# First attention of a two-layer decoder: queries and keys projected once, staged by ScalarE, halves of heads swapped by DMA

**Profiler page.** How to read it: one execution, slowest core, us unless ns; L and a number is a source line. 1 busy time by engine, 2 the same in 40 slices (tenths; PEclk the granted TensorE clock), 3 DMA queues, 4 the chain that set the end, 5 groups by cost and what they waited for, 6 DMA issues and landing times. The chain is left out here.

```text
span 2346.5 us, 90647 instructions
## 1 busy us (share of the span) xinstructions
PE 2092.1 (89%) x39947; PEld 1474.4 (63%) x39947; DVE 1504.3 (64%) x3187; ACT 1109.2 (47%) x1883; POOL 686.4 (29%) x731
## 2 busy tenths in 40 slices
PE   5999999889986688778999999999999997997998
PEld 3566666556543576226878777888878873466446
DVE  7878787456657734777777777777777764344214
ACT  2233334556666766674444544544444533234324
POOL 4656564022213100203333333333333332000000
PEclk8999999999998999989999999999999997976998
DMA  4000000000000000100000000000000001002001
GB/s 92 2 2 2 3 2 3 5 1 0 0 3 12 0 2 5 26 1 3 4 4 4 4 5 4 4 4 4 4 4 4 4 4 50 0 1 72 1 0 36
DMA packets 36492, 22.62 MB, mean 10 GB/s; under 512 B 16809, under 2 KB 32113, under 8 KB 36146
## 3 DMA queue, kind: packets, MB, share of 16 engines
q1 hardware_dynamic: 36146, 17.38, 2.9%
HBM read 15.28 MB, written 2.10 MB: 7 GB/s over the span
## 5 line engine op out<-in xcount | busy, mean ns | idle before, releaser
L1793 PEld LDWEIGHTS psum<-dr_kq,dr_kSq 64*64 64x64 f32 x6144 | 199.6, 136 | 67.8 <-issue 58.5
L1793 PE MATMUL psum<-dr_kq,dr_kSq 64*64 64x64 f32 x6144 | 226.2, 222 | 8.7 <-DVE dr_G L2404 2.9
L2105 ACT ACTIVATE dr_Y<-psum 128x256 f32<-128x256 f32 x160 | 62.9, 393 | 315.9 <-PE psum L1799 314.5
L1793 PE MATMUL psum<-dr_GT,dr_Y 64*64 64x32 f32 x5120 | 186.9, 221 | 12.8 <-issue 12.3
L1799 PE MATMUL psum<-dr_G,dr_CT 64*64 64x32 f32 x5120 | 187.2, 223 | 1.6 <-issue 1.4
L1793 PEld LDWEIGHTS psum<-dr_GT,dr_Y 64*64 64x64 f32 x5120 | 166.3, 135 | 20.2 <-issue 15.8
L1799 PEld LDWEIGHTS psum<-dr_G,dr_CT 64*64 64x64 f32 x5120 | 167.8, 136 | 2.7 <-issue 2.7
L2194 POOL TENSOR_TENSOR dr_kSq<-dr_kSq,dr_decay 128x256 f32<-128x256 f32 x128 | 99.5, 777 | 222.5 <-PE psum L1793 219.5
L1799 PE MATMUL psum<-dr_Y,dr_GT 64*64 64x32 f32 x4096 | 147.3, 219 | 14.4 <-issue 13.3
L1799 PEld LDWEIGHTS psum<-dr_Y,dr_GT 64*64 64x64 f32 x4096 | 135.3, 135 | 38.6 <-issue 36.9
L2395 DVE COPY_PREDICATED dr_PT<-dr_level_masks,psum 128x256 f32<-128x256 uint32 x192 | 102.8, 535 | 88.1 <-PE psum L1793 85.3
(11 more groups left out here) (396 smaller groups left out, 5691.3 us busy)
## 6 DMA issues: line engine op xcount, KB each, us to landing
topk_w<-in_L_ffn_w_dram SPq DMA_DIRECT2D x16, 256.0 KB, 6.1
attn_w_x_rows<-in_x_dram SPq DMA_DIRECT2D x4, 512.0 KB, 6.1
out_dram<-store_rows SPq DMA_DIRECT2D x4, 512.0 KB, 3.5
dout_w<-in_L_attn_Wff_dram SPq DMA_DIRECT2D x3, 256.0 KB, 3.1
attn_w_rows<-in_L_attn_Wq_dram SPq DMA_DIRECT2D x1, 256.0 KB, 6.7
attn_w_rows<-in_L_attn_Wk_dram SPq DMA_DIRECT2D x1, 256.0 KB, 6.2
attn_w_rows<-in_L_attn_Wv_dram SPq DMA_DIRECT2D x1, 256.0 KB, 5.5
attn_w_rows<-in_L_attn_Wo_dram SPq DMA_DIRECT2D x1, 256.0 KB, 4.9
```

The costliest lines, as they stand in the source:

```text
L1793: last = nc.tensor.matmul(out(r), lhsT(r), rhs(r), start=True, stop=True)
L2105: act.activation(half_of(Y[l], l, 0), ZG[:, ZS].rearrange("p (m l) -> p m l", l=1 << l), ACT.Copy).then_inc(z_kept[l], 1)
```

**Starting point.**

| what | us |
|---|---|
| time, median of 3 runs (2323.34 to 2348.25) | 2340.59 |
| the profiled execution: its time, its span | 2348.2, 2346.5 |
| busy in the span: PE, DVE, ACT, POOL | 2092.1, 1504.3, 1109.2, 686.4 |
| first attention without its weights | 35 to about 430 |
| one step (the same DVE instruction starts at 199.91 and 211.44) | 11.53 |
| a leading portion, ahead of the steps (every second DVE cos pass: 41.42, 44.39) | 1.49 |
| starts of two groups of three projection matmuls after one another (202.09, 202.74) | 0.65 |
| DVE cos or sin pass, 128x512 (L450) | 0.74 |
| the rest of DVE in a step: row maximum, shift, row sum, reciprocal, add | 1.22, 1.23, 1.21, 0.25, 0.35 |
| ACT in a step: four passes of 128x1024 (L537, L532, L543, L526) | 1.02, 1.05, 1.02, 1.02 |
| ACT, a 128x512 pass out of PSUM (L892, another stage) | 0.59 |
| a loop return, as PE's wait ("issue", longest of 2) | 2.2 |
| SP issuing the load of a 128x128 float32 table (L212) | 0.43 |

**Computes.**

```python
def _rotate_half(x):
    half = x.shape[-1] // 2
    return jnp.concatenate([-x[..., half:], x[..., :half]], axis=-1)
q = input_embeds @ Wq.T + bq                 # (64, 64, 128) @ (128, 1024)
k = input_embeds @ Wk.T + bk
v = input_embeds @ Wv.T + bv
q, k, v = (split_heads(q), split_heads(k), split_heads(v))
q = q * cos + _rotate_half(q) * sin
k = k * cos + _rotate_half(k) * sin
scores = jnp.einsum('bhqd,bhkd->bhqk', q, k) * scale
attn = jax.nn.softmax(scores, axis=-1)
out = jnp.einsum('bhqk,bhkd->bhqd', attn, v)
...
return out @ Wo.T + bo
```

**Modification.** The swapped weights and biases go. Each portion is projected once into one PSUM bank; ScalarE adds the bias and stages it in SBUF; SyncE swaps the halves of heads by four DMAs of 32 partitions each; VectorE multiplies the staged tile and the swapped one, both in SBUF, by the tables. TensorE projects one step further ahead, and the loop of steps is written out as a straight program.

```diff
-    w.q, w.k, w.q_rot, w.k_rot, w.v = (s.sb(n, [P, AD], BF16) for n in ("wqT", "wkT", "wqT_rot", "wkT_rot", "wvT"))
+    w.q, w.k, w.v = (s.sb(n, [P, AD], BF16) for n in ("wqT", "wkT", "wvT"))
...
-                if rot is not None:
-                    for c in range(2):
-                        last = act.activation(rotated(rot[:, :])[:, :, c, :], rotated(half_bank[n][:, 0:AD])[:, :, 1 - c, :],
-                                              ACT.Copy)
-                    last.then_inc(rotated_kept, 1)
...
+        plain = [[s.sb(f"plain{u}{st}", [P, G]) for st in range(4)] for u in range(2)]
+        swapped = [s.sb(f"swapped{st}", [P, G]) for st in range(4)]
...
-            wide, hp = (2 * (st % 2), 2 * (st % 2) + 1), u % QT * 2 + st // 2
-            cols = slice(hp * P, (hp + 1) * P)
-            for wt, bank in zip(KINDS[st % 2], wide):
-                for part in range(3):
-                    last = nc.tensor.matmul(k.bank[bank][:, :], wt[:, cols], w.parts[:, part, group_cols(p, u)],
-                                            start=(part == 0), stop=(part == 2))
+            kind, hp = place(p, st)
+            if p > 0:
+                pe.wait_ge(staged, (p - 1) * 4 + (st + 1))
+            for part in range(3):
+                last = nc.tensor.matmul(k.bank[BANK[st]][:, :], (w.q, w.k)[kind][:, hp * P:(hp + 1) * P],
+                                        w.parts[:, part, p // QT * G:(p // QT + 1) * G], start=(part == 0), stop=(part == 2))
             last.then_inc(projected, 1)
+
+        def act_stage(act, p, st):
+            kind, hp = place(p, st)
+            act.wait_ge(projected, p * 4 + (st + 1))
+            if p > 1:
+                act.wait_ge(turned, (p - 2) * 4 + (st + 1))
+            act.activation(plain[p % 2][st][:, :], k.bank[BANK[st]][:, :], ACT.Identity, bias=w.bias[:, kind, hp:hp + 1]
+                           ).then_inc(staged, 1)
+
+        def sync_swap(sync, p, st):
+            sync.wait_ge(staged, p * 4 + (st + 1))
+            if p > 0:
+                sync.wait_ge(turned, (p - 1) * 4 + (st + 1))
+            for quarter in range(4):
+                to, fro = quarter * AK // 2, (quarter ^ 1) * AK // 2
+                sync.dma_start(swapped[st][to:to + AK // 2, :], plain[p % 2][st][fro:fro + AK // 2, :]).then_inc(landed[st], 16)
...
         def pe_step(pe, t, u, first=False, project=True, last=False):
-            p, pu = t + AHEAD, u + AHEAD
+            p = t + AHEAD + 1
+            project = p < NT
...
         def dve_rope(dve, p, u, st):
-            dve.wait_ge(projected, p * 4 + (st + 1))
...
-            for part, dst in enumerate((by_cos[r], by_sin[r])):
-                last = dve.scalar_tensor_tensor(dst[:, :].rearrange("p (n t) -> p n t", t=T),
-                                                k.bank[2 * r + part][:, :].rearrange("p (n t) -> p n t", t=T),
-                                                w.bias[:, 2 * r + part, hp:hp + 1],
-                                                tab[:, part:part + 1, :].to_broadcast([P, BG, T]), ALU.add, ALU.mult)
+            for part, (src, dst) in enumerate(((plain[p % 2][st], by_cos[r]), (swapped[st], by_sin[r]))):
+                if part == 1:
+                    dve.wait_ge(landed[st], 64 * (p + 1))
+                last = dve.tensor_tensor(dst[:, :].rearrange("p (n t) -> p n t", t=T),
+                                         src[:, :].rearrange("p (n t) -> p n t", t=T),
+                                         tab[:, part:part + 1, :].to_broadcast([P, BG, T]), ALU.mult)
             last.then_inc(turned, 1)
...
         def act_step(act, t, u, first=False, project=True, last=False):
+            p = t + AHEAD + 1
+            project = p < NT
+            if project:
+                act_stage(act, p, 0)
+                act_stage(act, p, 1)
...
         def steps(eng, step):
             step(eng, -1, -1, first=True)
-            with eng.Fori(0, NT // LOOP - 1) as i:
...
+            for t in range(NT):
+                step(eng, t, t, project=t + AHEAD < NT, last=t == NT - 1)
+
+        @block.sync
+        def _(sync):
+            for p in range(NT):
+                for st in range(4):
+                    sync_swap(sync, p, st)
...
-            for p in range(QT):
+            for p in range(AHEAD):
                 for st in range(4):
-                    if p or st >= 2:
-                        pe.wait_ge(turned, p * 4 + (st - 1))
-                    pe_project(pe, p, p, st)
-            pe.wait_ge(turned, 4 * QT - 1)
+                    pe_project(pe, p, st)
+            pe.wait_ge(staged, 4 * AHEAD - 1)
```

More of the change, by code:

```diff
@@ L163, in attention_weights @@
     w = Core()
-    w.q, w.k, w.q_rot, w.k_rot, w.v = (s.sb(n, [P, AD], BF16) for n in ("wqT", "wkT", "wqT_rot", "wkT_rot", "wvT"))
+    w.q, w.k, w.v = (s.sb(n, [P, AD], BF16) for n in ("wqT", "wkT", "wvT"))
     w.o = s.sb("woT", [P, NR, D])
-    w.bias = s.sb("qk_bias", [P, 4, NR])
+    w.bias = s.sb("qk_bias", [P, 2, NR])
     w.o_bias = s.sb("o_bias", [P, 1])
@@ L174, in attention_weights @@
         first, second = ([t.sb(f"{n}{u}", [P, G]) for u in range(3)] for n in ("first_left", "second_left"))
-        bias_col = t.sb("qk_bias_col", [P, 4, NR], BF16)
+        bias_col = t.sb("qk_bias_col", [P, 2, NR], BF16)
         bv_col, bo_col = t.sb("bv_col", [P, NR], BF16), t.sb("bo_col", [P, 1], BF16)
@@ L178, in attention_weights @@
         (rows_loaded, small_loaded, eye_ready, x_turned, x_kept, first_part, first_left, second_part, second_left, third_part,
-         turned, kept, rotated_kept, bias_ready, wobv_ready, small_ready, ones_ready) = t.sems(
+         turned, kept, bias_ready, wobv_ready, small_ready, ones_ready) = t.sems(
             "rows_loaded", "small_loaded", "eye_ready", "x_turned", "x_kept", "first_part", "first_left", "second_part",
-            "second_left", "third_part", "turned", "kept", "rotated_kept", "bias_ready", "wobv_ready", "small_ready",
+            "second_left", "third_part", "turned", "kept", "bias_ready", "wobv_ready", "small_ready",
             "ones_ready")
@@ L185, in attention_weights @@
         half_bank = [k.bank[i].bitcast(BF16) for i in range(8)]
-        rotated = lambda ap: ap.rearrange("p (h c e) -> p h c e", c=2, e=AK // 2)
         XC = NT // 4
@@ L203, in _ @@
                 for n, name in enumerate(("bq", "bk")):
[L204 to L209, removed]
+                    sync.dma_start(bias_col[:, n, :], k.a[f"L0_attn_{name}"].rearrange("(r p) -> p r", p=P)
+                                   ).then_inc(small_loaded, 16)
                 sync.dma_start(bv_col[:, :], k.a["L0_attn_bv"].rearrange("(r p) -> p r", p=P)).then_inc(small_loaded, 16)
@@ L258, in _ @@
                 act.activation(group(w.parts[:, 0, :], g), group(k.X, g), ACT.Copy).then_inc(first_part, 1)
-            for n, (plain, rot) in enumerate(((w.q, w.q_rot), (w.k, w.k_rot), (w.v, None), (w.o, None))):
+            for n, plain in enumerate((w.q, w.k, w.v, w.o)):
                 act.wait_ge(turned, n + 1)
@@ L297, in _ @@
                     split_rest(i - 3)
-            dve.wait_ge(small_loaded, 16 * 14)
+            dve.wait_ge(small_loaded, 16 * 6)
             dve.tensor_copy(w.bias[:, :, :], bias_col[:, :, :]).then_inc(bias_ready, 1)
@@ L328, in rope_attention @@
         total, inv = (s.sb(n, [P, AH]) for n in ("row_sum", "row_inv"))
-        (projected, turned, roped, v_made, v_kept, scored, maxed, shift_ready, exp_ready, summed, inv_ready, probs_ready,
+        landed = s.sems(*[f"landed{st}" for st in range(4)])
+        (projected, staged, turned, roped, v_made, v_kept, scored, maxed, shift_ready, exp_ready, summed, inv_ready, probs_ready,
          probs_turned, probsT_ready, attended, heads_ready, out_ready, added) = s.sems(
-            "projected", "cos_sin_ready", "roped", "v_made", "v_kept", "scored", "maxed", "shift_ready", "exp_ready",
+            "projected", "staged", "cos_sin_ready", "roped", "v_made", "v_kept", "scored", "maxed", "shift_ready", "exp_ready",
             "summed", "inv_ready", "probs_ready", "probs_turned", "probsT_ready", "attended", "heads_ready", "out_ready",
@@ L336, in rope_attention @@
         AHEAD = QT + 1
-        LOOP = 2 * QT
         S_BANK = k.psum[:, 4:6, :]
@@ L341, in rope_attention, with place, pe_project @@
         Y_BANK = k.bank[6][:, 0:TT]
[L342 to L350, removed]
-            wide, hp = (2 * (st % 2), 2 * (st % 2) + 1), u % QT * 2 + st // 2
-            cols = slice(hp * P, (hp + 1) * P)
-            for wt, bank in zip(KINDS[st % 2], wide):
-                for part in range(3):
-                    last = nc.tensor.matmul(k.bank[bank][:, :], wt[:, cols], w.parts[:, part, group_cols(p, u)],
-                                            start=(part == 0), stop=(part == 2))
-            last.then_inc(projected, 1)
+        BANK = (0, 2, 1, 3)
+        def place(p, st):
+            return st % 2, p % QT * 2 + st // 2
+        def pe_project(pe, p, st):
```

(42 more changed lines are left out.)

**Effect.** The edit cost 2.3% of the run time.

| | median us | lowest to highest | runs |
|---|---|---|---|
| before | 2337.78 | 2323.34 to 2349.58 | 10 |
| after | 2392.11 | 2377.74 to 2403.34 | 10 |

The ratio after to before is 1.0226, 95% interval 1.0186 to 1.0266: slower by about 54 us. The profiled execution of after has a span of 2396.4 us.

The account below looks back on a forecast made before the run. VectorE and GpSimd excluding each other were to set a 13.4 us step: steps +53, leading passes +16, loop returns and weight copies -9, first landing +3, about +63 in total; 2403 us predicted, range 2350 to 2450.

Parts of the forecast that it names:

- TensorE is no longer the limit: First attention: taking out twelve of 24 query and key matmuls, 2.6 us, leaves TensorE about 9 us a step.
- VectorE's two-operand passes and GpSimd exclude each other: Projecting steps: VectorE's 9.3 us of work plus about 4.1 us of blocking make 13.4 us; over 28 steps, +53.
- The leading portions, +16 us by the exclusion, and +3 us for the first landing: The 16 leading rope passes go from 1.49 us to 2.5 each, +16; the first swap's landing adds +3.
- The issuing engine keeps up with 7 us a step: Sixteen swap transfers a step, asked for a step ahead: latency hidden if issues of about 0.43 us keep up.
- Loop returns and weight copies, -9 us: Three loop returns of about 2.2 us and the rotated weight copies are gone: -9 us.
- The strongest way to the other side: Exclusion is rare in practice and VectorE's 9.3 us sets the step: 2275 us; chance 0.12 of faster by over 1%.

Follow-up runs that it names:

- paired swaps: The kernel after with the tables in PSUM, and one transfer swapping a query and a key tile together: 2284.32 us, ratio to before 0.9798.

**Why the prediction came out as it did.**

The main cause of the slowdown is that VectorE's rope passes, once both their operands lie in SBUF, and GpSimd's adds and normalisation exclude each other. VectorE's own work, 8.8 us, would have fitted into the old step of 11.53 us; with 3.8 us of blocking the step is 12.63 us, and the 2.6 us of matmuls that the change saves gain nothing. With the cosine and sine tables moved to PSUM (and one projection sharing a bank to make room), the kernel took 2337.4 us against 2392.1 (ratio to before 1.0047, where the change as it is has 1.0226). With the transfers taken out and the exclusion kept, the step stayed at 12.63 us and the kernel took 2376.0 (ratio 1.0181). With GpSimd's adds cut to an eighth besides, and VectorE's passes left alone, it fell to 10.7 us. The Trainium skill, "SBUF — State Buffer", section "SBUF: two separate sides", calls the pair of ports that the two engines share an exclusive lock which a VectorE instruction with two SBUF inputs and a GpSimd instruction hold one at a time. The traces agree: a pass took 2.38 us beside a normalisation, 0.68 us with nothing beside, 0.69 us beside an add when one operand was in PSUM.

- *TensorE is no longer the limit.* Right: its busy time fell from 98.0 to 75.3 us in 100. Its own limit was put at about 9 us a step; with exclusion and transfers both gone, and TensorE busy 91 us of 100, a step was 9.5 us and every fourth 10.9.
- *VectorE's two-operand passes and GpSimd exclude each other, as one pair of instructions in the weight preparation showed.* Right in kind. The step was put at 13.4 us and was 12.63, so this term was 28 x 1.9 = 53 us where 1.1 us a step gives about 31. What missed is the size of VectorE's work and blocking: 9.3 us of work from recorded durations, where instructions start 0.05 to 0.1 us before the last one's recorded end and 8.8 us was used; and 4.1 us of blocking, which was 3.8.
- *The leading portions, +16 us by the exclusion, and +3 us for the first landing.* The size held (first heads 19.2 us later) but not the reason. An issue was put at 0.43 us, from a load issued once; in a row they took 0.63, so that four made 2.53 us a portion, just over the 2.28 us of the exclusion. Without transfers the leading part was 7.8 us shorter, and 25.7 us with the exclusion gone too.
- *The issuing engine keeps up with 7 us a step.* Wrong: sixteen issues of 0.63 to 0.71 us take 10 to 11 us. It did not show in the steps because the exclusion was longer still; it showed as soon as the exclusion was gone, as the kernel with the tables in PSUM stayed at 2337 us and came to 2284 only with half as many transfers.
- *Loop returns and weight copies, -9 us.* The loop alone was worth 4.5 us in the trace: the steps before show two returns (13.9 and 13.7 us in place of 11.5), not three. The attention began 0.9 us sooner.
- *Not foreseen.* At the start of each group of 512 tokens, every fourth step, TensorE waits for GpSimd's last add of keys before it can make scores: about 4.5 us in each of six steps, where the kernel before waited 2.6 us for these adds in the whole stage. Such a step takes 14.9 to 16.1 us and the next 10.4 to 11.5, on average 1.0 us more than two steps of 12.63, 6.2 us in all. It is not the exclusion's alone, as the kernel with neither exclusion nor transfers shows it too (10.9 us against 9.5). The seventh such wait, 5.1 us, falls where the projecting ends, and TensorE works at the lower granted clock for the next 9 us (a group of scores 1.99 us in place of 1.16): 46.4 us for the last five steps against 40.5.

The account, in the profiled executions: lead 19.2, 26 steps x 1.10 = 28.6, group starts 6.2, last five 5.9, loop returns -4.5, together 55.4 us, as the last heads come 55.5 us later. The whole profiled executions differ by 49.9 us (spans 2396.4 and 2346.5) and the medians by 54.3; what the stages behind the attention gave back was not traced to a cause. The predicted 2403 us came so near 2392.11 partly by luck: too large a step term covered the terms left out. The strongest way to the other side, 2275 us if exclusion did not bind, needed more than the exclusion gone: 2337.4 us were measured with the exclusion alone gone, 2284.3 with half as many transfers besides, 2273.6 with none.

What stays open: the paired swaps were not tried with the tables in SBUF, and how much the lower clock costs in the leading part and in the last steps was not separated from the waits by any run.

**What to carry to other kernels.**

Moving VectorE's input from PSUM to SBUF is no neutral change when GpSimd works beside it: add GpSimd's busy time to that of VectorE's two-operand SBUF passes, and compare the sum with the step. Here 7.0 and 5.0 us stood against a step of 11.53. If the sum does not fit, keep one operand in PSUM; a small table copied there once was enough. A sum that fits is no proof that nothing blocks: with GpSimd's adds cut to an eighth the two need about 8.2 us (4 x 0.32 + 1.90 and 8 x 0.62), and VectorE still lost 1.7 us beside the normalisation in a step of 10.74. Count the transfers as well as the bytes: with the tables in PSUM, half as many transfers of twice the size brought the ratio to the kernel before from 1.0047 to 0.9798, so 2% faster than before.

**What was new about the hardware.**

- The exclusion works in both directions, and the waiting is inside the recorded duration, not in the idle time before it: a normalisation of 1.90 us showed as 2.22, an add of 1.27 as 1.65, a pass of 0.68 as 2.38. An engine can be 98% busy in the profile and wait nearly a third of that (3.8 of 12.63 us).
- For one and the same operation it depends on where the operands are: `tensor_tensor` took 0.69 us at most with one operand in PSUM, beside equally busy GpSimd adds. A row sum with its one input in SBUF (1.21 us) was not stretched by the add beside it; a cast from float32 to bfloat16 with one input in SBUF was, in the weight preparation of the kernel before (1.38 us from 13.37 on, beside GpSimd's subtraction; 0.41 us from 12.31 on, with nothing beside).
- A transfer of 32 partitions costs its issuing engine a median of 0.59 us, and a mean of 0.69 us with its waits taken off (over 369 and 192 of them), the same at 64 KB and at 128 KB; landing was 2.0 and 2.3 us after issue. The Trainium skill, "DMA: Bandwidth & Descriptors", section "Rules for kernel authors", says of spreading DMAs over several issuing engines that "it only saves sequencer issue time"; no run here shows it, but issue time was the limit of this stage once the exclusion was gone.
